# Two transformer layers on 8 cores: opening loads reordered, GpSimd held back at two norms, epsilon on VectorE, products regrouped

## What was changed

SyncE issues the first half of x, then the first conditioning weights as two halves (scales, shifts), then the second half of x. VectorE normalises the first half and sums the conditioning weights before it turns to the second half. ScalarE takes the first h ahead of rounding the first weights. Epsilon is added by VectorE instead of GpSimd. GpSimd waits for h_low of norm 8 and of norm 9 (layer two's cross-attention and feed-forward) before it adds the output bias and splits weights. In the last feed-forward the first three up-projections do their two products with h_high first, then their products with h_low. In layer two's self-attention the second group of queries is projected ahead of the first keys of the second half of tokens. The opening keep_warm between the two transposes goes from 4 to 14.

```diff
--- before.py
+++ after.py
@@ -173,6 +173,7 @@
     q_sin_t = v_or_q[:, HP * HALF:2 * HP * HALF].rearrange("p (s i) -> p s i", s=HP)
 
 
+    ada_0_scales_in = sem("ada_0_scales_in")
     ident_in, vectors_in, tables_in = sem("ident_in"), sem("vectors_in"), sem("tables_in")
     x_arrived = [sem(f"x_arrived{i}") for i in range(2)]
     staged = [sem(f"staged{i}") for i in range(SLOTS)]
@@ -184,8 +185,8 @@
     coef_steps, coef_ready = sem("coef_steps"), sem("coef_ready")
     ctx_steps, ctx_std, ctx_turned, ctx_ready = (
         sem(n) for n in ("ctx_steps", "ctx_std", "ctx_turned", "ctx_ready"))
-    stats_done, aggr_done, rstd_steps, normed = (
-        sem(n) for n in ("stats_done", "aggr_done", "rstd_steps", "normed"))
+    stats_done, aggr_done, var_ready, rstd_done, normed = (
+        sem(n) for n in ("stats_done", "aggr_done", "var_ready", "rstd_done", "normed"))
     turned, h_act, h_dve = sem("turned"), sem("h_act"), sem("h_dve")
     biased, out_done, x_updated = sem("biased"), sem("out_done"), sem("x_updated")
 
@@ -412,7 +413,6 @@
                 .then_inc(x_arrived[half], 16)
 
         load_x(0)
-        load_x(1)
         for c in order:
             if c.index == SLOTS + 2:
 
@@ -421,6 +421,14 @@
             if c.index >= SLOTS:
 
                 sp.wait_ge(*order[c.index - SLOTS].done)
+            if c.index == 0:
+
+                scales = slice(0, CHUNK // 2)
+                shifts = slice(CHUNK // 2, CHUNK)
+                sp.dma_start(c.raw[:, scales], c.src[:, scales]).then_inc(ada_0_scales_in, 16)
+                sp.dma_start(c.raw[:, shifts], c.src[:, shifts]).then_inc(staged[c.slot], 16)
+                load_x(1)
+                continue
             sp.dma_start(c.raw, c.src).then_inc(staged[c.slot], 16)
         for t in range(HT):
             sp.wait_ge(x_updated, outs_before(5, 0) + t + 1)
@@ -471,12 +479,9 @@
 
             for i, t in enumerate(tiles(NORMS[m][1])):
                 n = HT * m + i
-                pool.wait_ge(aggr_done, n + 1)
-                pool.tensor_tensor(rstd[:, t, :], mv[:, t, 1:2], eps[:, :], ALU.add)\
-                    .then_inc(rstd_steps, 1)
-                pool.wait_ge(rstd_steps, 2 * n + 1)
+                pool.wait_ge(var_ready, n + 1)
                 pool.tensor_tensor(rstd[:, t, :], rstd[:, t, :], minus_half[:, :], ALU.pow)\
-                    .then_inc(rstd_steps, 1)
+                    .then_inc(rstd_done, 1)
 
         def add_bias(k, half):
 
@@ -577,12 +582,14 @@
                 rotate_k(s + 2)
             do_split(*rest_at.get(s, []))
         norm_std(8)
+        pool.wait_ge(h_dve, 4 * 9)
         add_bias(4, 0)
         do_split("out4_0", "out4_1")
         for g in range(HP // 2 - 1):
             cross_normalise(pool, "pool", 4, g)
         do_split("ff1_0", "ff1_1")
         norm_std(9)
+        pool.wait_ge(h_dve, 4 * 10)
         add_bias(5, 0)
         do_split("out5_0")
 
@@ -594,11 +601,14 @@
 
         PRODUCTS = ((0, 0), (1, 0), (0, 1))
 
-        def mm_parts(to, weights, acts, low_done, acts_turned=False, begins=True, ends=True):
+        def mm_parts(to, weights, acts, low_done, acts_turned=False, begins=True, ends=True,
+                     only=range(3)):
 
 
             steps = [(kt, w, y) for w, y in PRODUCTS for kt in range(len(weights))]
             for n, (kt, w, y) in enumerate(steps):
+                if n // len(weights) not in only:
+                    continue
                 if n == 2 * len(weights):
                     pe.wait_ge(*low_done)
                 lhs, rhs = weights[kt][w], acts[kt][y]
@@ -1044,7 +1054,7 @@
 
 
 
-        def up(k, n):
+        def up(k, n, only=range(3)):
             z, m, half = sig[k], n % FT, n // FT
             free = z.gated if k == 2 else z.gelu
             if n >= 4:
@@ -1061,8 +1071,9 @@
                                [[w[:, at + kt * P:at + kt * P + P] for w in qk_or_ff]
                                 for kt in range(KT)],
                                [[y[:, kt, tokens(half)] for y in h] for kt in range(KT)],
-                               h_low(norm_of(k, half)))
-            ins.then_inc(z.up, 1)
+                               h_low(norm_of(k, half)), only=only)
+            if 2 in only:
+                ins.then_inc(z.up, 1)
 
         def inner_ready(k, n):
 
@@ -1086,7 +1097,7 @@
         pe.wait_ge(ident_in, 16)
         keep_warm(18)
         norm_turn(0)
-        keep_warm(4)
+        keep_warm(14)
         norm_turn(1)
         keep_warm(8)
         h_ready(0)
@@ -1155,11 +1166,11 @@
         project_v(3, 0, V1_BANKS[0])
         norm_turn(7)
         project_v(3, 1, V1_BANKS[1])
+        pe.wait_ge(sig[3].q_cos, 2)
+        project(3, 1, 0, O_BANK, tokens(0), sig[3].q_proj)
         h_ready(7)
         pe.wait_ge(sig[3].first_k_rot, 2)
         project(3, 0, 1, PROJ_BANK, tokens(1), sig[3].k_proj)
-        pe.wait_ge(sig[3].q_cos, 2)
-        project(3, 1, 0, O_BANK, tokens(0), sig[3].q_proj)
         pe.wait_ge(sig[3].k_cos, 2)
         project(3, 1, 1, PROJ_BANK, slice(0, N), sig[3].k_proj)
         self_attention(3)
@@ -1197,7 +1208,11 @@
         norm_turn(9)
         keep_warm(10)
         h_ready(9)
-        for n in range(FT):
+        for n in range(3):
+            up(5, n, range(2))
+        for n in range(3):
+            up(5, n, [2])
+        for n in range(3, FT):
             up(5, n)
         out_half(5, 0, FT)
 
@@ -1464,9 +1479,8 @@
 
 
 
-        do_round("qk0_0a", "qk0_0b")
         h_out(0)
-        do_round("v0_0")
+        do_round("qk0_0a", "qk0_0b", "v0_0")
         h_out(1)
         first_high(0, 0)
         first_high(1, 0)
@@ -1562,6 +1576,9 @@
             dve.bn_stats(stats[:, t, :], x[:, t, :]).then_inc(stats_done, 1)
             dve.wait_ge(stats_done, n + 1)
             dve.bn_aggr(mv[:, t, :], stats[:, t, :]).then_inc(aggr_done, 1)
+            dve.wait_ge(aggr_done, n + 1)
+            dve.tensor_scalar(rstd[:, t, :], mv[:, t, 1:2], EPS, None, ALU.add)\
+                .then_inc(var_ready, 1)
 
         def renew(k, *token_tiles):
 
@@ -1574,7 +1591,7 @@
             for i, t in enumerate(tiles(half)):
                 if i not in only:
                     continue
-                dve.wait_ge(rstd_steps, 2 * (HT * m + i + 1))
+                dve.wait_ge(rstd_done, HT * m + i + 1)
                 dve.tensor_scalar(xn[:, t, :], x[:, t, :], mv[:, t, 0:1], rstd[:, t, :],
                                   ALU.subtract, ALU.mult).then_inc(normed, 1)
 
@@ -1600,8 +1617,11 @@
 
         def sum_ada_0(c):
 
-            dve.wait_ge(*chunks["ada0"].arrived)
             dve.wait_ge(vectors_in, 16)
+            if c < 2:
+                dve.wait_ge(ada_0_scales_in, 16)
+            else:
+                dve.wait_ge(*chunks["ada0"].arrived)
             weights = ada_by_channel(0)[:, c, :]
             dve.scalar_tensor_tensor(out=weights, in0=weights, scalar=1.0, in1=cond, op0=ALU.mult,
                                      op1=ALU.mult, accum_out=ada_sums[:, 0, c:c + 1])\
@@ -1984,14 +2004,15 @@
 
 
 
-        for m in range(2):
-            for i in range(HT):
-                norm_stats(m, i)
+        for i in range(HT):
+            norm_stats(0, i)
         norm_apply(0)
-        norm_apply(1)
         for c in range(4):
             sum_ada_0(c)
+        for i in range(HT):
+            norm_stats(1, i)
         ada_out(0)
+        norm_apply(1)
         h_out(0)
         rest("qk0_0a")
         h_out(1)
```

## The computation

```python
# layer 0
h = ada_ln(x, t, n1_w, n1_b); x = attn(h, h, q1, k1, v1, o1) + x
h = ada_ln(x, t, n2_w, n2_b); x = attn(h, context, q2, k2, v2, o2) + x
h = ada_ln(x, t, n3_w, n3_b); x = ff(h) + x          # a * gelu(gate), 256 -> 2*1024 -> 256
# layer 1
h = adaln(x, c, ln1, g1, b1); x = attn_rope(h, h) + x
h = adaln(x, c, ln1, g1, b1); x = attn_rope(h, ln(context)) + x
h = adaln(x, c, ln2, g2, b2); x = gelu(h @ ff_w1 + ff_b1) @ ff_w2 + ff_b2 + x

def ada_ln(x, t, W, b):
    scale, shift = split(t @ W + b, 2)
    return (x - mean(x)) * rsqrt(var(x) + 1e-5) * (1 + scale) + shift
```

## The kernel as it stood

| | |
|---|---|
| time, median of 3 | 379.65 us (378.43 to 381.11) |
| profiled execution, own time | 379.8 us |
| its span, slowest core | 377.3 us (cores 373.0 to 377.3) |
| PE busy | 354.3 us, 94% |
| DVE busy | 286.6 us, 76% |
| ACT busy | 239.0 us, 63% |
| POOL busy | 203.7 us, 54% |
| chain that ended last | PE 70%, DVE 12%, ACT 7%, POOL 6%, DMA 2%, issue 2% |

### Profiler output for the unedited kernel

The page is one execution under the profiler, slowest core; times in us unless marked ns, Lnnn a source line. Parts: engine busy times, 40 slices in busy tenths (PEclk is TensorE's granted clock), DMA queues, the critical chain, the costliest instruction groups (busy, mean ns, idle before and its releaser), DMA issues.

```text
span 377.3 us, 7050 instructions; the slowest of 8 cores (373.0 to 377.3 us)
## 1 busy us (share of the span) xinstructions
PE 354.3 (94%) x2530; PEld 288.0 (76%) x2530; DVE 286.6 (76%) x626; ACT 239.0 (63%) x566; POOL 203.7 (54%) x296
## 2 busy tenths in 40 slices
PE   4699999999999999999999999899999988988987
PEld 3687767868777776887899999767776657788976
DVE  1867489797898998378887889899888976579472
ACT  1457678486877787338856426458888998433472
POOL 3299603630305983163758739868488952354660
PEclk9999999999999999999999999999999999999999
DMA  6393002333002152004101511300011111230000
GB/s 155 145 295 116 3 0 111 83 115 111 3 3 111 50 219 68 2 3 165 43 0 43 178 47 57 113 2 20 37 56 44 42 58 56 111 115 0 2 0 30
DMA packets 8833, 26.53 MB, mean 70 GB/s; under 512 B 1216, under 2 KB 2528, under 8 KB 8800
## 3 DMA queue, kind: packets, MB, share of 16 engines
q1 hardware_dynamic: 8512, 25.87, 21.0%
q10 hardware_dynamic: 288, 0.21, 0.3%
HBM read 25.82 MB, written 0.26 MB: 69 GB/s over the span
## 4 chain that ended last, share of the span: by engine, by line
PE 70%; DVE 12%; ACT 7%; POOL 6%; DMA 2%; issue 2%; SPq 0%; DVEq 0%; ACTq 0%; POOLq 0%
PE bank L607 32%; PE bank L729 11%; PE bank L716 11%; PE bank L696 8%; PE bank L943 3%; ACT probs L1305 3%; DMA x<-x_dram 2%; POOL qk_or_ff_low L453 2%; POOL rstd L478 1%; PE bank L919 1%; ACT probs L1319 1%; PE bank L932 1%; DVE neg_max L1929 1%; POOL v_or_xq_w_low L453 1%; PE bank L1032 1%
## 5 line engine op out<-in xcount | busy, mean ns | idle before, releaser
L1305 ACT ACTIVATE probs<-bank,neg_max 128x512 f32<-128x512 f32 x96 | 65.6, 696 | 12.3 <-DVE neg_max L1806 12.1
L1806 DVE TENSOR_REDUCE neg_max<-bank 128x1 f32<-128x512 f32 x96 | 61.1, 678 | 9.3 <-PE bank L696 9.2
L1312 ACT ACTIVATE probs_t_or_rot<-bank 128x512 f32<-128x512 f32 x72 | 41.6, 603 | 27.4 <-PE bank L716 27.2
L716 PEld LDWEIGHTS bank<-ident,probs 128*128 128x128 f32 x384 | 42.0, 140 | 15.7 <-issue 8.7
L716 PE MATMUL bank<-ident,probs 128*128 128x128 f32 x384 | 52.5, 278 | 1.2 <-ACT probs_t_or_rot L1312 0.7
L729 PE MATMUL bank<-probs_t_or_rot,v_or_q 128*64 128x256 f32 x384 | 46.7, 385 | 0.2
L453 POOL TENSOR_TENSOR qk_or_ff_low<-stage,qk_or_ff_high 128x256 fp32r<-128x256 f32 x54 | 40.9, 788 | 6.5 <-DVE h_low L1598 6.1
L1826 DVE TENSOR_SCALAR probs<-probs,recips 128x512 f32<-128x512 f32 x64 | 39.9, 628 | 1.1
L607 PE MATMUL bank<-h_high,qk_or_ff_high 128*128 128x256 f32 (+1 forms) x150 | 38.2, 336 | 2.6 <-ACT h_t L1227 1.1
L729 PEld LDWEIGHTS bank<-probs_t_or_rot,v_or_q 128*64 128x64 f32 x384 | 25.8, 136 | 15.3 <-issue 4.8
L607 PE MATMUL bank<-h_low,qk_or_ff_high 128*128 128x256 f32 (+1 forms) x150 | 35.4, 318 | 2.0 <-DVE h_low L1598 2.0
(11 more groups left out here) (165 smaller groups left out, 834.8 us busy)
## 6 DMA issues: line engine op xcount, KB each, us to landing
stage<-w_out_dram SPq DMA_DIRECT2D x12, 512.0 KB, 3.5
stage<-w_qk_dram SPq DMA_DIRECT2D x7, 512.0 KB, 4.0
stage<-w_ff_dram SPq DMA_DIRECT2D x6, 512.0 KB, 3.6
stage<-ada_w_dram SPq DMA_DIRECT2D x5, 512.0 KB, 4.3
stage<-w_v_dram SPq DMA_DIRECT2D x4, 512.0 KB, 4.5
stage<-w_xq_dram SPq DMA_DIRECT2D x4, 512.0 KB, 3.3
stage<-ctx_k_dram SPq DMA_DIRECT2D x4, 384.0 KB, 3.5
stage<-ctx_v_dram SPq DMA_DIRECT2D x4, 384.0 KB, 3.7
```

What stands on the lines that cost most here:

```text
L716: ins = pe.transpose(bank[TURN_BANKS[i % 2]][:, jt * P:jt * P + P], probs[:, i, jt * P:jt * P + P], ident[:, :])
L1305: act.activation(probs[:, i, :], bank[SCORE_BANKS[i]][:, :], ACT.Exp, bias=neg_max[:, n % 8:n % 8 + 1], scale=1.0, accum_out=sums[:, n % 8 ...
L1312: act.activation(probs_t(nq)[:, i % 2, :, it * P:it * P + P], bank[TURN_BANKS[i % 2]][:, :].rearrange("p (j i) -> p j i", j=JT), ACT.Copy) ...
L1806: dve.tensor_reduce(neg_max[:, n % 8:n % 8 + 1], bank[SCORE_BANKS[i]][:, :], AX.X, ALU.max, negate=True).then_inc(z.neg_max, 1)
```

## Forecast, written ahead of the run

TensorE was taken to bound most of the kernel (PE busy 94% of the span). Terms of 1.0 + 1.1 + 1.1 + 0.5 = 3.7 us took 379.65 to 375.9 us, range 373.4 to 378.6.

## Measured

Change in run time: -1.1%.

| | before | after |
|---|---|---|
| time, median of 5 runs | 379.65 us (378.43 to 381.11) | 375.47 us (374.19 to 375.96) |
| ratio | | 0.9892, 95% interval 0.9867 to 0.9916 |
| span of the slowest core, profiled | 377.3 us | 373.7 us |
| spans of the eight cores, profiled | 373.0 to 377.3 us | 371.9 to 373.7 us |

The kernel is 4.2 us faster.

What follows compares the result with a forecast made beforehand.

Steps and rivals of the forecast that it cites:

- the opening: Kernel start: first half's normalising and the conditioning sums go ahead of the late second half of x, 1.0 us gained.
- layer two's cross-attention: Two h_low subtractions before TensorE's restart, each 0.83 us beside GpSimd against 0.42 us; holding GpSimd back gains 1.1 us.
- the last feed-forward: TensorE's 0.97 us idle hole, filled by shorter h_low and high products of three tiles first; 1.1 us with the restart.
- epsilon: Exposed norms: adding it on VectorE drops a 0.19 us GpSimd step per tile, at some VectorE cost; 0.5 us gained.
- the moved queries: Layer two's self-attention: no gain, as the second keys wait for VectorE's rotation of the first keys.
- the danger that the forecast named as its way to be slower: Second half of x lands 4 us later and GpSimd splits the last projection's weights too late; about 381.5 us.
- a faster clock sooner: Opening: the longer warm-up might bring TensorE's faster clock sooner; none of it counted.

## Looking back

### Why the total came out close, with one step wrong and some luck

The forecast was 375.9 us and the time is 375.47 us: 4.2 us gained where 3.7 us were summed. The sum was 1.0 us for the opening, 1.1 us for layer two's cross-attention, 1.1 us for the last feed-forward and 0.5 us for epsilon. The closeness is in part luck: the opening's term isn't borne out, the terms for the last feed-forward and for epsilon came out at about half, and what filled the gap is a narrower spread between the cores, for which the sum had no term.

**The main cause.** The largest shown part is the late group: GpSimd held back until VectorE has made h_low (the low part of the normalised input) in layer two's cross-attention and last feed-forward, with the products by three in that feed-forward and the moved queries, which gain nothing. With the opening and epsilon as before and only this group kept, the kernel took 377.47 us, ratio 0.9944 (0.9911 to 0.9977): 2.1 of the 4.2 us, from two executions. Its trace is 1.7 us shorter from the third norm on (209.2 instead of 210.9 us), on every core. From the mean core it takes about 2 us whatever stands beside it: 374.84 to 372.80 us alone, 374.61 to 372.33 us beside epsilon, 374.34 to 372.70 us beside the new opening. Undoing the two waits alone cost 0.9 us of time and 1.35 us of mean span.

**GpSimd held back: right, and why.** It was forecast that the subtraction making h_low would fall from 0.83 us to about 0.42 us, worth 1.1 us at the cross-attention. Measured 0.43 us, and the stretch from h_low of that norm to h_low of the next went from 32.08 to 30.83 us. Of these 1.25 us some 0.25 us are the next norm's cast on VectorE (0.54 to 0.29 us), so 1.0 us is left. The Trainium skill, "SBUF — State Buffer", section "Who interferes with whom", says that a VectorE instruction with two inputs in SBUF contends with a GpSimd instruction that reads SBUF; this trace agrees, with 0.83 us beside GpSimd and 0.43 us alone for the same subtraction.

**The last feed-forward: mechanism right, size half.** Two cures, the shorter h_low and the products by three, were counted once, as 1.1 us. From h_low of its norm to the end it went from 13.46 to 13.06 us, and with the shorter cast ahead of it that makes 0.65 us. About 0.3 us were given back by the danger that the forecast named as its way to be slower: GpSimd splits the last projection's weights late. It ends at 363.49 us and TensorE starts that projection at 363.59 us, having waited 0.49 us; without the hold GpSimd was done 2.3 us ahead of TensorE. In that kernel without the hold the same stretch was 12.75 us, so the products by three alone gave 0.7 us, and the hold gained nothing here: 0.25 us from the cast against 0.3 us given back.

**Epsilon: small, and smaller than said.** 0.5 us was forecast. Alone on the kernel before it gave a ratio of 0.9984 (0.9963 to 1.0006), which is not clear of noise, 0.2 us of mean span, and 0.2 us from the third norm on.

**The moved queries: right.** Nothing was forecast; from h_low to the second keys it is 3.16 us after and 3.15 us before.

**The opening: the step that failed.** The reasoning was that the second half of x lands late, near 10 us, so that the normalising and the conditioning sums put ahead of it come free, 1.0 us. That was read on one core, the slowest. On four of the eight cores of the same execution the half was there by 6.3 us. And the sums have a load of their own to wait for: after the change the first of them begins at 7.18 to 8.40 us, on seven of eight cores after a wait for the conditioning vector. Issued later, the second half of x now lands at 8.8 to 9.6 us on every core (issue at 2.2 us, 6.6 to 7.4 us to landing). Against the late cores that isn't the 1 us later that was estimated; against the early ones it is about 3 us later. So the early cores lose and the late ones gain: the first neg_max, VectorE's first maximum over attention scores, came at 17.22 to 22.60 us before and at 18.50 to 19.45 us after. With the opening put back whole and the rest kept, the kernel took 375.54 us against 375.47 us, and mean spans were 372.33 and 372.37 us. Alone on the kernel before, the new opening took 0.5 us off the mean span. Beside the rest it moves the mean core by nothing that was measured.

**What makes up the other 2 us.** The forecast had no term for the spread between cores. The slowest core lay 2.2 us above the mean core before (377.22 and 375.01 us, 12 executions) and 1.05 us after (373.42 and 372.37 us, 5 executions). So 1.15 us of the gain is a narrower spread. One source of that spread is TensorE's clock in the opening. In the kernel before, the first projections ran slowly on two of eight cores, with 0.63 us instead of 0.40 us for a pair of matmuls. One of the two shows a granted clock of 0.61 from 17 to 20 us; in other variants it is 0.50, the 1.2 GHz level. TensorE had been partly idle before that, between the transposes of the two halves. The first neg_max then comes 0.8 to 2.5 us later. In three traces with the new opening, fourteen transposes and epsilon on VectorE it happened on none of 24 cores. With four transposes in the place of fourteen it happened on five of eight, the kernel took 377.1 us, and its mean span was 1.3 us longer. The forecast named this (a faster clock sooner) and counted none of it. The Trainium skill, "TensorE: Matmul & The Clock Gate", section "Part 1: The HAM clock gate", says that TensorE runs at 1.2 or 2.4 GHz by how busy it has lately been; the stretches at 0.50 and 1.00 agree.

**Against it**, and so left open: the old opening with epsilon on VectorE had slow first projections on four of eight cores and still took 375.54 us. It starts its first h up to 1.6 us earlier than the new one on the cores where x comes soon, which may pay for the clock; no run separates the two. Nor do fourteen transposes rule the slow clock out: it was on one core of eight with the second half of x issued ahead of the conditioning weights, and on one and two of eight in the two kernels that had the new opening with epsilon on GpSimd. Whether epsilon or the opening carries the second 2 us isn't settled: the late group alone is at ratio 0.9944, with epsilon at 0.9887, and their intervals overlap; the late group with the opening has no time.

**Not foreseen: the function table.** With h moved ahead of the weights' rounding on ScalarE, its table load of 1.28 us began only after the coefficients, at 11.31 us on the slowest core. With one dummy activation ahead of it the first neg_max came 0.7 us earlier on the mean of the cores and the mean span was 1.0 us shorter. The new opening gives the 0.7 us away; that kernel has no time.

### What to carry to other kernels

Read a load that seems late on all cores, not on the slowest alone: where its arrival varies from 6 to 10 us between cores, reordering around it trades the early cores for the late ones, and at best the spread is gained. Ask too what the work that is moved up waits for itself. When an engine is held back so that another runs undisturbed, follow what the held one hands over next, up to where it is needed. When the first operation of ScalarE is moved behind a wait, its table load moves with it.

### What the runs showed of the hardware that was not expected

- The same 256 KB, issued second in the queue, landed at 5.90 to 10.52 us on the eight cores of one execution of the kernel before.
- In the opening, the first projections ran slowly (0.63 us for a pair of matmuls) on 20 of 40 cores in the five traces with four transposes between the two turns, and on 4 of 48 in the six with fourteen. The fourteen are 1.7 to 2.2 us of TensorE time. On core 6 of the changed kernel it still sat idle for 1.47 us behind them, so they held up nothing there.
- The granted clock in the records can miss it. Core 0 of the kernel before shows 1.00 from 14 to 20 us, while its matmul pairs take 0.63 us, like those that the records show at 0.50:

```profile
18.06 0.63 PE L607 MATMUL bank<-h_low,qk_or_ff_high 128*128 128x256 f32 x2
...
21.28 0.40 PE L607 MATMUL bank<-h_low,qk_or_ff_high 128*128 128x256 f32 x2
```
